# Clearing DMAs held until x has landed, and rows of a chunk issued four chunks ahead of its weights, in a fused state-space, attention and mixture-of-experts layer

## Chip, cores and metric

The kernel runs on one core of a Trainium2 chip. The metric is the device time of one execution in microseconds (us), the median of several runs.

## What is computed

32 sequences of 256 tokens with 128 features (8192 tokens) go through a layer of two halves, both with adaptive scale, shift and gate (`mod`, from a conditioning vector). Cut to what matters:

```
h = layernorm(x) * (1 + ca) + sa
x = x + ga * ssm(h)                      # conv, softplus dt, scan over 256 steps with 16 states, gate
h = layernorm(x) * (1 + cb) + sb
x = x + gb * ffn(h)
# in ffn: attention over the 32 axis, then experts
probs = softmax(ln2(h1) @ router_weight);  top_p, top_i = top_k(probs, 2)     # 8 experts, 2 per token
# each expert takes at most cap = 2560 of its (token, choice) pairs, in order
act = gelu(tokens_of_expert @ moe_w1[e])                                       # 128 -> 512
out = act @ moe_w2[e]                                                          # 512 -> 128
h1 + sum over a token's choices of top_p * out
```

## The kernel before

The whole layer is one program of blocks that run one after the other: `scan_phase`, `norm_mid`, `attention`, `experts`, `combine`. Inside a block every engine has its own instruction queue, written out by hand, and engines meet by semaphores. `wait(eng, sem, n)` waits until a semaphore has reached n, and is left out for n of 0 or less.

**The row table.** `slots` is a table in device memory, one row of 132 numbers (128 features, token number, two weights, first choice) for each place that an expert may fill. GpSimd scatters the tokens' rows into it during attention (L1099); places that nobody fills must hold blank rows, so the whole table is first overwritten with blanks. This is done by SP in `scan_phase` (L275): 74 DMAs of 528 KB from a constant in device memory to `slots`, the last in SP's queue of that block. Ahead of them stand the loads of small tensors, then x in token order into `bufH` (first 1024 columns, next 1024, the remaining 6144: `x_first`, `x_next`, `x_late`), x transposed into `bufX` (2048 columns, then 6144: `xT_early`, `xT_late`, L267 and L269), and the later weights (L271). At the block's end SP waits for weights and clearing. GpSimd is the first to wait for `x_late` (`centre(2)`, L528) and for `xT_late` (`add_skip(2)`, L587).

**The experts.** The rows are worked in N = 71 chunks of 256 rows, each of one expert. Which expert and which place in the table a chunk has is known only at run time: `tabulate` in attention puts the numbers into `expert_no` and `first_seat`, and SP reads them into registers. For chunk c the engines do:

- SP: read both registers (L1395, L1396); wait for `turned` and `weight_ready` up to c-5 (six row buffers `xr`, NX = 6); issue the rows (L1399, 132 KB); wait for `made` up to c-2 (three weight buffers, NW = 3); issue w1 and w2 of the chunk's expert (L1401, L1402, 256 KB each).
- TensorE, step n of its loop: `turn(n)` transposes the rows (L1410), `widen(n-1)` multiplies by w1 (L1418), `narrow(n-2)` by w2 (L1427) and marks `made`.
- ScalarE: gelu in two halves (L1445). VectorE: scale and shift of the transposed rows (`scale_x`, L1453), weights of the result (`scale_y`, L1481, which waits for `made`), then `weigh` of the newest chunk (L1461 to L1469, marks `weight_ready`), and a piece of the residual every second step (L1474).
- GpSimd: two indirect DMAs that store the results by token into `sums` (L1500). NY = 3 output buffers `yo`; `scale_y` waits until the one it writes has been stored.

In SP's queue the rows of chunk c+1 thus stand behind the weights of chunk c:

```python
wait(sp, turned, c - NX + 1)
wait(sp, weight_ready, c - NX + 1)
sp.dma_start(xr[c % NX][:], src[:, bass.ds(seat, 1), :, :]).then_inc(x_in[c % NX], 16)
wait(sp, made, c - NW + 1)
sp.dma_start(w1[c % NW][:], t["w1"][:, bass.ds(expert, 1), :]).then_inc(w_in[c % NW], 16)
```

Of the kernel before, what the change touches and what calls it, by code (L numbers as in the profile page):

```python
# [29 lines left out]
NE, FFN = 8, 512  # L30
CAP = -(-NT * 2 * 5 // (NE * 4))
SEAT = 256
NSEAT = (2 * NT + NE * (SEAT - 1)) // SEAT
BLANK = 8 * P
SLOTS = -(-((NE - 1) * NT + NSEAT * SEAT) // BLANK) * BLANK
# [68 lines left out]
def wait(eng, sem, value):  # L104

    if isinstance(value, int) and value <= 0:
        return
    eng.wait_ge(sem, value)


def build(nc, t):
# [11 lines left out]
    with top:  # L123
# [28 lines left out]
        norm_mid(nc, t, sb, ps, sems, E)  # L152
        attention(nc, t, sb, ps, sems, E)
        experts(nc, t, sb, ps, sems, E)
        combine(nc, t, sb, ps, sems, E)

# [22 lines left out]
def scan_phase(nc, t, sb, ps, sems, E):  # L179
# [25 lines left out]
    with ExitStack() as st:  # L205
# [51 lines left out]
        @block.sync  # L257
        def _(sp):
            xTok = t["x"].rearrange("p n d -> p (n d)")
            sp.dma_start(E.bufH[:, 0:GR], xTok[:, 0:GR]).then_inc(x_first, 16)  # L260
            sp.dma_start(E.con[:], t["con"][:, 0:CONST_COLS]).then_inc(con_in, 16)
            for dst, name in small:
                sp.dma_start(dst, t[name]).then_inc(small_in, 16)
            for dst, name in soon:
                sp.dma_start(dst, t[name]).then_inc(weights_in, 16)
            sp.dma_start(E.bufH[:, GR:2 * GR], xTok[:, GR:2 * GR]).then_inc(x_next, 16)
            sp.dma_start(E.bufX[:, 0:2 * GR], t["xT"][:, 0:2 * GR]).then_inc(xT_early, 16)  # L267
            sp.dma_start(E.bufH[:, 2 * GR:NT], xTok[:, 2 * GR:NT]).then_inc(x_late, 16)
            sp.dma_start(E.bufX[:, 2 * GR:NT], t["xT"][:, 2 * GR:NT]).then_inc(xT_late, 16)  # L269
            for dst, name in later:  # L270
                sp.dma_start(dst, t[name]).then_inc(weights_late, 16)  # L271
            rows = t["slots"][0:SLOTS, :].rearrange("(n p r) d -> n p (r d)", p=P, r=8)
            blank = t["con"][:, CONST_COLS + BLANK_AT:].rearrange("p (k x) -> p k x", k=NBLANK)
            for k in range(SLOTS // BLANK):
                sp.dma_start(rows[k], blank[:, k % NBLANK, :]).then_inc(cleared, 16)  # L275
            sp.wait_ge(weights_late, 16 * len(later))
            sp.wait_ge(cleared, 16 * (SLOTS // BLANK))
# [1084 lines left out]
def experts(nc, t, sb, ps, sems, E):  # L1362

    NX, NW, NY = 6, 3, 3
    N = NSEAT
    SUB = SEAT // P
    with ExitStack() as st:
        def many(n, name, shape, dt=F32):  # L1370
            return [sb(st, f"{name}{i}", shape, dt) for i in range(n)]

        w1, w2 = many(NW, "w1_", [P, FFN]), many(NW, "w2_", [P, 4, D])
        xr = many(NX, "exr", [P, SUB, ROW])
# [7 lines left out]
        w_in = sems(st, *[f"e_w_in{i}" for i in range(NW)])  # L1382
        x_in = sems(st, *[f"e_x_in{i}" for i in range(NX)])
# [4 lines left out]
        src = t["slots"][0:SLOTS, :].rearrange("(c j p) d -> p c j d", p=P, j=SUB)  # L1388
# [2 lines left out]

        @block.sync
        def _(sp):
            for c in range(N):
                expert = sp.value_load(E.expert_no[0:1, c:c + 1], min_val=0, max_val=NE - 1)  # L1395
                seat = sp.value_load(E.first_seat[0:1, c:c + 1], min_val=0, max_val=SLOTS // SEAT - 1)  # L1396
                wait(sp, turned, c - NX + 1)
                wait(sp, weight_ready, c - NX + 1)
                sp.dma_start(xr[c % NX][:], src[:, bass.ds(seat, 1), :, :]).then_inc(x_in[c % NX], 16)  # L1399
                wait(sp, made, c - NW + 1)  # L1400
                sp.dma_start(w1[c % NW][:], t["w1"][:, bass.ds(expert, 1), :]).then_inc(w_in[c % NW], 16)  # L1401
                sp.dma_start(w2[c % NW][:], t["w2"][:, bass.ds(expert, 1), :, :]).then_inc(w_in[c % NW], 16)  # L1402

        @block.tensor
        def _(pe):
# [210 lines left out]
```

## Time and profile before

| | us |
|---|---|
| median of three runs | 1506.69 |
| lowest and highest | 1502.92, 1507.92 |
| the profiled execution | 1509.07 |
| its span | 1507.3 |
| TensorE busy (share of the span) | 1210.2 (80%) |
| VectorE busy | 1093.8 (73%) |
| ScalarE busy | 810.7 (54%) |
| GpSimd busy | 649.6 (43%) |
| experts, first row DMA to last matmul of a chunk | about 1121 to 1459 |

The profile is one execution on the chip. A busy share is an average over the whole span, in which the blocks have different limits; the views by stretch and in order of time tell more of one block. PE is TensorE's matmuls and PEld its loads of the stationary operand, DVE is VectorE, ACT ScalarE, POOL GpSimd, SP SyncE; with a q behind the name it is the engine's instruction queue, where DMA issues show. In the names, `w<-in_w` is a weight load, `exr` the row buffers. A matmul in fp32 shows as more than one record. "PEclk" is the clock that TensorE was granted, 1.00 for 2.4 GHz and 0.50 for 1.2 GHz.

### The profile page before, as it was taken

Reading aid. Unit: us, or ns where it says so; the run is one execution under the profiler, and the core shown is the slowest. Engines: PE = TensorE matmul, PEld = TensorE weight load, DVE = VectorE, ACT = ScalarE, POOL = GpSimd, SP = SyncE. Lnnn points to the kernel's source line nnn. Section 1 sums busy time; section 2 is a strip of 40 time slices with the busy share of each in tenths; the row PEclk is TensorE's granted clock in tenths of the full one; section 3 lists DMA queues with packets and bytes.
Section 4 is the critical chain, followed back from the end, with each engine's and each line's share of the span. In section 5 each row is a group of like instructions: output and inputs, shape, how many; then the busy total and the mean of one; then the engine's idle time right before and its main releaser. Section 6 shows DMA issues by size and latency. Waiting matters only on the chain. (4 is left out here: it accounts for less than half of the span.)

```text
span 1507.3 us, 23771 instructions
## 1 busy us (share of the span) xinstructions
PE 1210.2 (80%) x8626; PEld 743.3 (49%) x8626; DVE 1093.8 (73%) x1997; ACT 810.7 (54%) x1126; POOL 649.6 (43%) x610
## 2 busy tenths in 40 slices
PE   5599999999999998885568887875308888888868
PEld 2243434343434343324445565654207777777758
DVE  5499999999999999996926788784614444444423
ACT  3788888888888887535965555431002222222210
POOL 6454555555546151202223337765743444444430
PEclk9699999999999999997868999985559999999988
DMA  9999000000000000000000001111124555555538
GB/s 352 303 325 320 23 0 0 0 1 0 0 0 1 0 1 0 0 0 0 1 2 3 3 3 37 39 49 40 52 86 133 173 178 174 171 169 176 174 111 325
DMA packets 68757, 129.24 MB, mean 86 GB/s; under 512 B 10784, under 2 KB 29376, under 8 KB 68256
## 3 DMA queue, kind: packets, MB, share of 16 engines
q1 hardware_dynamic: 57696, 105.54, 22.0%
q0 software_dynamic: 8640, 17.97, 3.4%
q10 hardware_dynamic: 2304, 4.20, 0.7%
q8 instruction: 69, 1.13, 0.3%
q14 instruction: 48, 0.39, 0.1%
HBM read 105.52 MB, written 62.16 MB: 111 GB/s over the span
## 5 line engine op out<-in xcount | busy, mean ns | idle before, releaser
L722 DVE TENSOR_TENSOR_SCAN g<-a,w 128x1024 f32<-128x1024 f32 x256 | 561.0, 2262 | 17.2 <-ACT a L455 12.9
L326 PE MATMUL yp<-g,diag_cb 128*128 128x512 f32 x1024 | 481.6, 609 | 40.5 <-DVE g L722 39.2
L326 PEld LDWEIGHTS yp<-g,diag_cb 128*128 128x128 f32 x1024 | 185.2, 191 | 326.1 <-issue 225.6
L455 ACT ACTIVATE a<-dt,A 128x1024 f32<-128x1024 f32 x256 | 287.8, 1147 | 107.3 <-DVE g L722 106.8
L1500 POOL DMA_INDIRECT sums<-eyo,etoken x142 | 136.3, 960 | 211.2 <-DVE eyo L1481 189.0
L1445 ACT ACTIVATE ehid<-e_pH 128x512 f32<-128x512 f32 x142 | 84.8, 597 | 250.0 <-PE e_pH L1418 250.0
L1481 DVE TENSOR_SCALAR eyo<-e_pY,eweight 128x128 f32<-128x128 f32 x142 | 43.3, 346 | 165.4 <-PE e_pY L1427 165.4
L556 POOL TENSOR_TENSOR u<-u,tap 128x1024 f32<-128x1024 f32 x42 | 99.2, 2361 | 129.8 <-ACT tap L406 125.9
L1099 POOL DMA_INDIRECT slots<-rows,idx x128 | 124.6, 973 | 52.7 <-issue 36.4
L1427 PEld LDWEIGHTS e_pY<-w,ehid 128*128 128x128 f32 x1136 | 140.0, 194 | 3.9
L1427 PE MATMUL e_pY<-w,ehid 128*128 128x128 f32 x1136 | 140.0, 277 | 0.0
L1418 PE MATMUL e_pH<-exT,w 128*128 128x256 f32 x568 | 137.8, 387 | 0.0
L1418 PEld LDWEIGHTS e_pH<-exT,w 128*128 128x128 f32 x568 | 104.5, 194 | 11.6
L1109 POOL TENSOR_TENSOR sc<-sc,mx 128x1024 f32<-128x1024 f32 x32 | 60.6, 1914 | 105.4 <-DVE mx L1340 105.4
L1410 PE MATMUL e_pX<-con,exr 128*128 128x128 f32 x142 | 31.2, 302 | 87.8 <-DMA exr<-slots 87.1
L306 PE MATMUL fp<-bufH,wi 128*128 128x512 f32 x128 | 67.6, 655 | 15.2 <-ACT bufH L373 9.3
L1453 DVE TENSOR_SCALAR exT<-e_pX,cols 128x256 f32<-128x256 f32 x71 | 38.2, 539 | 40.7 <-PE e_pX L1410 40.5
L1335 DVE STREAM_TRANSPOSE sc<-psL 128x2048 f32<-128x2048 f32 x16 | 37.0, 2314 | 41.2 <-PE psL L994 41.2
L1410 PEld LDWEIGHTS e_pX<-con,exr 128*128 128x128 f32 x142 | 15.2, 144 | 98.9 <-DMA exr<-slots 98.3
L580 POOL TENSOR_TENSOR bufX<-bufX,mix 128x1024 f32<-128x1024 f32 x8 | 18.9, 2357 | 97.3 <-ACT mix L446 97.1
L1123 ACT ACTIVATE kd<-psKV,con 128x256 f32<-128x256 f32 x64 | 25.1, 474 | 64.6 <-PE psKV L969 64.6
L1019 PE MATMUL psP<-ot,wpz 128*128 128x256 f32 x128 | 39.0, 458 | 24.4 <-DVE bufA L1350 24.4
(222 smaller groups left out, 1847.2 us busy)
## 6 DMA issues: line engine op xcount, KB each, us to landing
slots<-in_con SPq DMA_DIRECT2D x74, 528.0 KB, 18.7
w<-in_w SPq DMA_DIRECT2D x142, 256.0 KB, 3.0
exr<-slots SPq DMA_DIRECT2D x71, 132.0 KB, 2.6
bufH<-sums SPq DMA_DIRECT2D x8, 512.0 KB, 10.8
bufA<-sums SPq DMA_DIRECT2D x8, 512.0 KB, 12.0
out<-cfo ACTq DMA_DIRECT2D x16, 256.0 KB, 5.6
bufH<-in_x SPq DMA_DIRECT2D x1, 3072.0 KB, 13.5
bufX<-in_xT SPq DMA_DIRECT2D x1, 3072.0 KB, 20.6
```

Of the source, the lines that this page charges most:

```text
L306: i = nc.tensor.matmul(o, E.wi[:, m * P:(m + 1) * P], E.bufH[:, lo:lo + CH], start=True, stop=True)
L326: i = nc.tensor.matmul(yp[h][:, q * CH:(q + 1) * CH], E.diag_cb[:, h, n, :], g_[j % G_RING][:, q * CH:(q + 1) * CH], start=(n == 0), stop= ...
L455: nc.scalar.activation(a[j_ring(g, j)][:], dt[g % 2][:, h, :], ACT.Exp, scale=E.A[:, h, n:n + 1]).then_inc(decay_ready, 1)
L556: nc.gpsimd.tensor_tensor(u[:, h, :], u[:, h, :], tap[n % 2][:], ALU.add).then_inc(tap_added, 1)
L722: nc.vector.tensor_tensor_scan(g_[j % G_RING][:], a[j_ring(g, j)][:], w[:], 0.0, ALU.mult, ALU.add).then_inc(scanned, 1)
L1099: pool.indirect_dma_start(t["slots"], bass.IndirectOffsetOnAxis(ap=idx[q % 2][:, k, j:j + 1], axis=0), rows[q % RING][:, j, :], None).then ...
L1109: nc.gpsimd.tensor_tensor(x, x, mx[c % 2][:, at].unsqueeze(2).to_broadcast([P, HALF, S]), ALU.subtract).then_inc(shifted[h], 1)
L1410: i = nc.tensor.transpose(pX[c % 2][:, j * P:(j + 1) * P], xr[c % NX][:, j, 0:D], E.ident)
L1418: i = nc.tensor.matmul(pH[c % 2][:, f, :], w1[c % NW][:, f * P:(f + 1) * P], xT[c % 2][:], start=True, stop=True)
L1427: i = nc.tensor.matmul(pY[c % 2][:, j * D:(j + 1) * D], hid[c % 2][:, f, j * P:(j + 1) * P], w2[c % NW][:, f, :], start=(f == 0), stop=(f ...
L1445: nc.scalar.activation(hid[c % 2][:, 2 * f:2 * f + 2, :], pH[c % 2][:, 2 * f:2 * f + 2, :], ACT.Gelu).then_inc(active, 1)
L1500: pool.indirect_dma_start(t["sums"], bass.IndirectOffsetOnAxis(ap=token[c % NX][:, j:j + 1], axis=0), yo[c % NY][:, j, :], None).then_inc( ...
```

## The change

In `scan_phase` SP waits for `x_late` and `xT_late` ahead of the first clearing DMA. In `experts` SP's loop issues the rows of chunk n and then the weights of chunk n-4 (LEAD = 4), each behind the same kind of wait as before; the weight buffers go from three to four (NW) and the output buffers from three to four (NY). The six row buffers stay.

```diff
--- before.py
+++ after.py
@@ -271,6 +271,8 @@
                 sp.dma_start(dst, t[name]).then_inc(weights_late, 16)
             rows = t["slots"][0:SLOTS, :].rearrange("(n p r) d -> n p (r d)", p=P, r=8)
             blank = t["con"][:, CONST_COLS + BLANK_AT:].rearrange("p (k x) -> p k x", k=NBLANK)
+            sp.wait_ge(x_late, 16)
+            sp.wait_ge(xT_late, 16)
             for k in range(SLOTS // BLANK):
                 sp.dma_start(rows[k], blank[:, k % NBLANK, :]).then_inc(cleared, 16)
             sp.wait_ge(weights_late, 16 * len(later))
@@ -1363,7 +1365,7 @@
 
 
 
-    NX, NW, NY = 6, 3, 3
+    NX, NW, NY, LEAD = 6, 4, 4, 4
     N = NSEAT
     SUB = SEAT // P
     with ExitStack() as st:
@@ -1391,15 +1393,17 @@
 
         @block.sync
         def _(sp):
-            for c in range(N):
-                expert = sp.value_load(E.expert_no[0:1, c:c + 1], min_val=0, max_val=NE - 1)
-                seat = sp.value_load(E.first_seat[0:1, c:c + 1], min_val=0, max_val=SLOTS // SEAT - 1)
-                wait(sp, turned, c - NX + 1)
-                wait(sp, weight_ready, c - NX + 1)
-                sp.dma_start(xr[c % NX][:], src[:, bass.ds(seat, 1), :, :]).then_inc(x_in[c % NX], 16)
-                wait(sp, made, c - NW + 1)
-                sp.dma_start(w1[c % NW][:], t["w1"][:, bass.ds(expert, 1), :]).then_inc(w_in[c % NW], 16)
-                sp.dma_start(w2[c % NW][:], t["w2"][:, bass.ds(expert, 1), :, :]).then_inc(w_in[c % NW], 16)
+            for n in range(N + LEAD):
+                if (c := n) < N:
+                    seat = sp.value_load(E.first_seat[0:1, c:c + 1], min_val=0, max_val=SLOTS // SEAT - 1)
+                    wait(sp, turned, c - NX + 1)
+                    wait(sp, weight_ready, c - NX + 1)
+                    sp.dma_start(xr[c % NX][:], src[:, bass.ds(seat, 1), :, :]).then_inc(x_in[c % NX], 16)
+                if (c := n - LEAD) >= 0:
+                    expert = sp.value_load(E.expert_no[0:1, c:c + 1], min_val=0, max_val=NE - 1)
+                    wait(sp, made, c - NW + 1)
+                    sp.dma_start(w1[c % NW][:], t["w1"][:, bass.ds(expert, 1), :]).then_inc(w_in[c % NW], 16)
+                    sp.dma_start(w2[c % NW][:], t["w2"][:, bass.ds(expert, 1), :, :]).then_inc(w_in[c % NW], 16)
 
         @block.tensor
         def _(pe):
```

SP's queue at the end of its part of `scan_phase`, before:

```order
L271 DMA router<-in_router 128x8
L275 DMA slots<-in_con 128x1056 x74
L205 UNCONDITIONAL_BRANCH [waits cleared,weights_late]
```

and with the change:

```order
L271 DMA router<-in_router 128x8
L277 DMA slots<-in_con 128x1056 [waits xT_late,x_late]
L277 DMA slots<-in_con 128x1056 x73
L205 UNCONDITIONAL_BRANCH [waits cleared,weights_late]
```

The first clearing DMA has two waits more, and all 74 and the waits at the block's end stand behind them.

SP's queue in `experts` from chunk 6 on, before (exr0 are the rows of chunk 6, w1_0 and w2_0 the weights of chunk 6; a TENSOR_LOAD reads a register value; ISA rows are address work and may carry waits):

```order
L1399 ISA [waits e_weight_ready,e_turned]
L1399 DMA exr0<-slots 128x2x132
L1401 ISA [waits e_made]
L1401 DMA w1_0<-in_w1 128x512
L1402 DMA w2_0<-in_w2 128x512
L1395 TENSOR_LOAD expert_no
L1395 ISA x2
L1396 TENSOR_LOAD first_seat
L1396 ISA x2
L1399 ISA [waits e_weight_ready,e_turned]
L1399 DMA exr1<-slots 128x2x132
L1401 ISA [waits e_made]
L1401 DMA w1_1<-in_w1 128x512
```

and with the change, from the rows of chunk 8 (exr2) on, with the weights of chunk 4 (w1_0) behind them:

```order
L1398 TENSOR_LOAD first_seat
L1398 ISA x2
L1401 ISA [waits e_weight_ready,e_turned]
L1401 DMA exr2<-slots 128x2x132
L1403 TENSOR_LOAD expert_no
L1403 ISA x2
L1405 ISA [waits e_made]
L1405 DMA w1_0<-in_w1 128x512
L1406 DMA w2_0<-in_w2 128x512
L1398 TENSOR_LOAD first_seat
L1398 ISA x2
L1401 ISA [waits e_weight_ready,e_turned]
```

Before, the rows of chunk 7 (exr1) stand behind the weights of chunk 6, which wait for `e_made`. Now rows stand ahead of weights that are four chunks older, and one of the two register reads has moved between them.

## Rows read from the trace of the kernel before

**Rows 1.** The page: GB/s in 40 slices of 37.7 us; the costliest group.
```profile
GB/s 352 303 325 320 23 0 0 0 1 0 0 0 1 0 1 0 0 0 0 1 2 3 3 3 37 39 49 40 52 86 133 173 178 174 171 169 176 174 111 325
...
L722 DVE TENSOR_TENSOR_SCAN g<-a,w 128x1024 f32<-128x1024 f32 x256 | 561.0, 2262 | 17.2 <-ACT a L455 12.9
```

**Rows 2.** Busy us by stage: PE PEld DVE ACT POOL, PEclk, DMA share, GB/s.
```profile
1150.00:1175.00 25.00, 21.02 (x130) 19.21 (x130) 10.10 (x45) 5.97 (x10) 9.59 (x10) 0.93 0.52 160
...
1425.00:1450.00 25.00, 21.28 (x133) 19.33 (x132) 9.19 (x44) 5.97 (x10) 9.59 (x10) 0.93 0.51 159
...
1200.00:1450.00 250.00, 213.18 (x1406) 193.26 (x1405) 116.06 (x506) 64.52 (x108) 103.36 (x108) 0.99 0.56 172
```

**Rows 3.** The waits, 1130 to 1452 us (us in total, times, longest).
```profile
PEld e_pX L1410 <- DMA exr<-slots: 58.2, 53, 2.8
```

**Rows 4.** Order of time, 1301 to 1310 us (start, duration, operation).
```profile
1301.05 0.44 PE L1410 MATMUL e_pX<-con,exr 128*128 128x128 f32 x2 [1.30 <-DMA exr<-slots]
...
1304.86 0.44 PE L1410 MATMUL e_pX<-con,exr 128*128 128x128 f32 x2
...
1305.17 0.33 SPq L1401 DMA_DIRECT2D w<-in_w  x1
...
1305.60 0.38 SPq L1402 DMA_DIRECT2D w<-in_w  x1
...
1306.27 0.22 DVE L1469 SCALAR_TENSOR_TENSOR eweight<-exr,limit,eweight 128x2 f32<-128x2 f32 x1
...
1307.00 0.53 DVE L1453 TENSOR_SCALAR exT<-e_pX,cols 128x256 f32<-128x256 f32 x1
...
1307.33 0.38 SPq L1399 DMA_DIRECT2D exr<-slots  x1
...
1309.82 0.44 PE L1410 MATMUL e_pX<-con,exr 128*128 128x128 f32 x2 [1.01 <-DMA exr<-slots]
```

**Rows 5.** Issue to landing: rows (page), then w2 alone (source view of L1402).
```profile
exr<-slots SPq DMA_DIRECT2D x71, 132.0 KB, 2.6
...
DMA to landing us min/median/max: 2.9/3.2/5.3
```

**Rows 6.** Order of time, TensorE: narrow, turn, widen, narrow.
```profile
1178.37 1.95 PE L1427 MATMUL e_pY<-w,ehid 128*128 128x128 f32 x16
1180.15 0.38 PE L1410 MATMUL e_pX<-con,exr 128*128 128x128 f32 x2
1180.37 1.89 PE L1418 MATMUL e_pH<-exT,w 128*128 128x256 f32 x8
1182.10 1.95 PE L1427 MATMUL e_pY<-w,ehid 128*128 128x128 f32 x16
```

**Rows 7.** The same view: `turn` of chunk 2 and of chunk 70.
```profile
1131.76 0.63 PE L1410 MATMUL e_pX<-con,exr 128*128 128x128 f32 x2
...
1449.55 0.44 PE L1410 MATMUL e_pX<-con,exr 128*128 128x128 f32 x2
```

**Rows 8.** Last piece of x: issue (order of time), landing (page).
```profile
7.36 0.78 SPq L269 DMA_DIRECT2D bufX<-in_xT  x1
...
bufX<-in_xT SPq DMA_DIRECT2D x1, 3072.0 KB, 20.6
```

**Rows 9.** Order of time, GpSimd: its first read of the later x (`centre(2)`).
```profile
47.05 1.27 POOL L516 TENSOR_TENSOR mix<-bufH 128x512 f32<-128x512 f32 x1
```

**Rows 10.** Order of time, experts' start: SP's issues, TensorE's first widen.
```profile
1121.31 0.42 SPq L1399 DMA_DIRECT2D exr<-slots  x1
...
1122.37 0.38 SPq L1402 DMA_DIRECT2D w<-in_w  x1
...
1124.04 0.38 SPq L1399 DMA_DIRECT2D exr<-slots  x1
...
1128.35 3.62 PE L1418 MATMUL e_pH<-exT,w 128*128 128x256 f32 x8
```

**Rows 11.** Source view of L1500: duration ns min/median/max of GpSimd's stores.
```profile
L1500 POOL DMA_INDIRECT sums<-eyo,etoken x142: 953/960/972, 1137.1 to 1461.7; - x142
```

## The prediction

> **What bounds the kernel now.** I read the page first. Its shares are averages over stages, so I used it for the traffic by slice and the big groups [rows 1] and asked for each stage. The change touches two: the first 160 us (clearing the row table) and the experts' loop (1119 to 1459 us). For the loop I read, in this order: busy time by engine, the waits, the order of time of two chunks, and the landing times.
>
> In the loop TensorE is busy for 213 of 250 us, the others for half or less [rows 2]. The waits say what ends TensorE's gaps: 58.2 us in 53 waits, every one before the transposes of a chunk (`turn`), and every one ended by the DMA that brings that chunk's rows [rows 3]. No matmul waits for expert weights.
>
> The order of time says why [rows 4]. I call T the start of `turn` in a step, here 1304.86. SP had been held by `made`; freed as the narrow matmuls end, it issues w1 at T+0.31 and w2 at T+0.74; then it reads two registers and issues the *next* chunk's rows at 1307.33, T+2.47. They land 2.6 us later [rows 5], at about T+5.1, and `turn` starts at 1309.82, T+4.96. The other step of the pair, 1301.05 to 1304.86, took 3.81 us with no wait. So rows stand in SP's queue behind the weights of the chunk ahead, and those behind `made`: a chain of queue order, not of bandwidth.
>
> What is TensorE's step without that wait? The narrow matmuls begin 1.78 us before the next `turn`, `turn` takes 0.22 before widen, widen 1.73 before narrow [rows 6]: **3.73 us**. From chunk 2's `turn` at 1131.76 to chunk 70's at 1449.55 [rows 7] are 317.79 us for 68 steps, 4.67 each.
>
> **Part 1, the clearing held back.** Removed: nothing. Added: two waits on SP; behind them stand 74 clearing DMAs and the waits that end the block. The last x piece is issued at 7.36 and lands 20.6 us later, at 27.96 [rows 8]; the clears, queued right behind it, now go from about 28. Two questions. Does x come sooner? Its first reader outside the early pieces is GpSimd at 47.05 us, with no idle before it [rows 9], and x lands by 28 already: gain 0, even if x came at once. Is the clearing late for anybody? The DMA engines move 303 to 352 GB/s in the four slices to 151 us, 23 in the fifth [rows 1]: the table is clear by about 156. A drained queue costs at most one landing, 2.6 to 3.2 us by the rows of small DMAs [rows 5], so it is clear by 160, and the block has 561 us of scans to run [rows 1]; SP has nothing else in it. Cost 0, bounds 0 and 0 as long as that cover stands; without it the 3 us would show.
>
> **Part 2, rows four chunks ahead.** The same three DMAs and two register reads per chunk, in another order: rows(n), then weights(n-4). Rows(n) wait for `turned` and for `weight_ready` of chunk n-6. VectorE's last instruction of `weigh` ends at 1306.49, T+1.63 [rows 4], and with the 0.31 that SP needed after `made` the rows of chunk n go at T(n-5)+1.9. They are read at T(n), five steps or 18.7 us later, and land in 2.6: **the 58.2 us of waits go**. Everything else that TensorE lost in these steps is in the same difference: 68 steps now 317.8, then 68 x 3.73 = 253.6, plus 0.5 for the first, which runs at low clock. Gain 63.7. I take 3.73 and not 3.81 from the pair above, since the latter began after a wait; 68 x 0.08 = 5.4 us is that term's bound, and it leads upward in time. I take 1.4 us of it (3.75 a step): gain 62.3.
>
> Inside that gain stands the clock. The stretch 1150 to 1175 has a mean granted clock of 0.93 with a DMA wait of up to 2.8 us in it [rows 2, 3], most others 1.00; another stretch near the end reads 0.93 too. 0.93 over 25 us is 3.5 us at the 1.2 GHz level, worth 1.75 us, so 3.5 for both. I count them as gone, with the waits. The Trainium skill (TensorE: Matmul & The Clock Gate, What's actually happening) states that "the default state is throttled, and activity releases the throttle"; by that rule the dips follow the waits. Were they independent, the sum would be 3.5 us longer.
>
> **Part 3, the weights and the fourth buffer.** SP is what is late next. Weights(n-4) stand behind rows(n), which wait for `weigh`. From w2's end to the next rows are 1.29 us for two register reads [rows 10], so one costs 0.65: w1 goes at T+1.9+0.38+0.65 = T+3.0, w2 at T+3.4, and lands after 3.2 us median, 5.3 at most [rows 5]: T+6.6, at most T+8.7. With three buffers `made` would be that of chunk n-7, true only at T(n-4), and a landing of 3.2 would leave 0.0 us; with four it is that of chunk n-8, true at T(n-5), 1.9 us before rows(n) go. Widen needs them two steps on, at 2 x 3.73 + 0.22 = 7.7. Slack 1.1 us at the median; a landing over 4.3 us costs the difference, at most 1.0. I put 1 us in the sum for the odd one. NY from 3 to 4 frees nothing that anybody waits for: cost and gain 0.
>
> **Part 4, the start.** Before, rows(0) go at 1121.31, w2(0) at 1122.37, and widen(0) runs at 1128.35 (held by rows(1)) [rows 10]. Now one register read less lies ahead of rows(0): 1120.7. Five rows go before the first weights, one each 0.38 + 0.65 + 0.05 = 1.08 us: rows(4) at 1125.0, w1(0) at 1126.0, w2(0) at 1126.5, landed 3.2 to 5.3 us later, 1129.7 to 1131.8; I take 3.6: widen(0) at 1130.1, **1.7 us later** (bounds 1.3 and 3.4). Later weights follow every 2.7 us (rows to rows now 2.73 [rows 10]), faster than a step. After the last `turn` nothing changes.
>
> **Sum** against the profiled execution (1509.07, its span 1507.3 and 1.8 around it): -62.3 + 1.7 + 1 = -59.6, so 1449.5. That execution lies 2.4 us above the median of the three runs, 1506.69; put on the median it is 1447.
>
> **The others, per chunk.** VectorE after `made`: scale_x ends at 1307.53, T+2.67 [rows 4], and its product is needed at the next widen, T+3.95: fits. GpSimd: two stores of 0.96 [rows 11] and 0.30 after each, 2.52: fits. DMA: 172 GB/s at 0.56 share now [rows 2]; 172 x 4.67/3.75 = 214 at 0.70: fits, as the clearing moved over 300 [rows 1].
>
> **Rivals.**
> *Weights become the wait (12%).* For: a slack of only 1.1 us, and landings up to 5.3 seen; rows and weights now leave in one burst. Against: the median 3.2, and no more than 0.70 share. If all landed in 5.3, the step is (3.4 + 5.3 - 0.22)/2 = 4.24; 68 x 0.51 = 35 us more: 1482. Half of them late: 1465.
> The Trainium skill (DMA: Bandwidth & Descriptors, Queues, rings and completion order) adds a mechanism: the mark of completion is written only after every earlier write of that DMA engine, across its queues. So the weights could also wait for GpSimd's stores, and the time would be this rival's. No row here shows it.
> *It stays as it is (3%).* A gap of the same size opens at another wait, or rows are not ready when SP asks; about 1507. Against: no other wait ends a TensorE gap [rows 3].
> *Slower: VectorE and GpSimd take turns (3%).* If GpSimd's descriptor work and VectorE's instructions excluded each other, a chunk would need VectorE's 116.06/250 x 4.67 = 2.17 us [rows 2] plus 2.52 plus two handovers of 0.31, 5.3 us: 68 x 0.64 = 44 us more, 1552. It decides once the exclusive parts together pass 4.67. Against: 142 stores took 953 to 972 ns [rows 11] with VectorE at work beside them. The Trainium skill (SBUF — State Buffer, Who interferes with whom) calls the pair of ports that these two share an exclusive lock; the even 960 ns say that this kernel's forms hardly meet there, and by the rule alone that is the time.
>
> **How the numbers follow.** Forecast (TensorE-bound steps) 82%: 1447. Low end: 3.73 a step, start 1.3, no late weight, and a run as fast as the lowest of before (3.8 under the median): 1441. High end: dips stay (3.5), 3.81 a step (4), start 3.4, together 1456; and half of the weights late, 1465, a little over: 1468. Beyond that lies all-late and the two last rivals. Faster by over 0.3% (what a measurement here can tell) 94%; within 3%, slower 3%.
>
> **What would show it.** The DMA waits before `turn` fall from 58.2 to under 3 us; turn-to-turn 3.75; chunk 0's widen near 1130; chunk 70's `turn` near 1390; granted clock 1.00 throughout; the clears issued from 28 and landed by 160. Wrong: waits for `w` before widen over 10 us, a step over 3.9, stores over 1 us, or anything moved before 1119 us.

## The result and the profile after

| | before | changed |
|---|---|---|
| median, us | 1505.26 (4 runs) | 1453.83 (4 runs) |
| lowest and highest | 1502.92, 1507.92 | 1451.28, 1456.05 |
| the profiled execution, its span | 1509.07, 1507.3 | 1456.05, 1454.3 |

The ratio is 0.9657, with a 95% interval of 0.9632 to 0.9683: 51 us faster. The forecast was 1447 in a range of 1441 to 1468.

First the page of the changed kernel: GB/s by slice of 36.4 us, the scans, and two landing times. They answer to [rows 1, 5, 8].

```profile
span 1454.3 us, 23773 instructions
...
GB/s 323 298 323 322 107 1 0 0 1 0 0 1 0 1 0 0 0 0 0 1 1 2 3 3 6 39 37 49 42 51 54 192 212 205 209 204 210 204 118 333
...
L724 DVE TENSOR_TENSOR_SCAN g<-a,w 128x1024 f32<-128x1024 f32 x256 | 561.1, 2263 | 17.7 <-ACT a L457 13.0
...
exr<-slots SPq DMA_DIRECT2D x71, 132.0 KB, 2.3
...
bufX<-in_xT SPq DMA_DIRECT2D x1, 3072.0 KB, 21.5
```

The scans are as they were. The traffic of the first 150 us is much the same, but lower in the first slice (323 against 352 GB/s), in which SP now stands still, and higher in the fifth (107 against 23, in a slice that begins 5 us earlier). Held-back clears do not bring x sooner: its last piece lands 21.5 us after its issue, against 20.6 before. The loop's traffic is up from about 175 to about 208 GB/s. The loop's own rows land a little sooner (2.3 us against 2.6).

The waits in the loop after its first chunk (us in total, times, longest), to be read against [rows 3]:

```profile
ACT ehid L1449 <- PE e_pH L1422: 183.6, 139, 3.4
...
PEld e_pH L1422 <- DMA w<-in_w: 7.6, 13, 1.0
...
PE e_pH L1422 <- DMA w<-in_w: 4.1, 9, 0.8
```

PEld's time is the one to compare with the 58.2 us of [rows 3]. The row wait before `turn` is gone altogether: 58.2 us to 0. In its place TensorE waits 7.6 us, 13 times, before `widen`, for the weights. ScalarE still waits only for TensorE.

The busy time by stage, against [rows 2] (PE, PEld, DVE, ACT, POOL, then clock, DMA share, GB/s):

```profile
1150.00:1175.00 25.00, 24.94 (x175) 23.36 (x174) 14.12 (x62) 7.30 (x13) 11.54 (x13) 1.00 0.67 202
1140.00:1390.00 250.00, 245.50 (x1690) 229.04 (x1689) 141.62 (x616) 77.62 (x130) 124.39 (x130) 1.00 0.68 206
```

TensorE is busy for 245.5 of 250 us, and the stretch that had a granted clock of 0.93 reads 1.00, as does the whole loop from 1140 to 1390.

One chunk in order of time, against [rows 4]; T is 1242.73:

```profile
1242.73 0.38 PE L1414 MATMUL e_pX<-con,exr 128*128 128x128 f32 x2
...
1244.16 0.22 DVE L1473 SCALAR_TENSOR_TENSOR eweight<-exr,limit,eweight 128x2 f32<-128x2 f32 x1
...
1244.60 0.39 SPq L1401 DMA_DIRECT2D exr<-slots  x1
...
1245.75 0.34 SPq L1405 DMA_DIRECT2D w<-in_w  x1
1246.19 0.38 SPq L1406 DMA_DIRECT2D w<-in_w  x1
...
1246.46 0.38 PE L1414 MATMUL e_pX<-con,exr 128*128 128x128 f32 x2
```

`turn` to `turn` is 3.73 us. The last instruction of `weigh` ends at T+1.65, the rows go at T+1.87, w1 at T+3.02 and w2 at T+3.46: the four offsets of the forecast (1.63, 1.9, 3.0, 3.4) to within 0.06 us. That is this chunk; the median of chunks 12 to 59 is T+1.95 for the rows, T+3.14 for w1 and T+3.57 for w2. The landing times of w2 (min/median/max) are these, and as such they hardly differ from [rows 5], though 11 of 71 are now over 4.3 us where 5 were:

```profile
DMA to landing us min/median/max: 3.0/3.2/5.0
```

Those of w1, issued 0.44 us ahead of w2, vary much less:

```profile
DMA to landing us min/median/max: 2.8/3.0/3.4
```

What a late w2 costs shows at the one issued at 1142.85, which landed 4.6 us later:

```profile
1146.68 0.38 PE L1414 MATMUL e_pX<-con,exr 128*128 128x128 f32 x2
1147.50 1.59 PEld L1422 LDWEIGHTS e_pH<-exT,w 128*128 128x128 f32 x8 [0.69 <-DMA w<-in_w]
...
1151.12 0.38 PE L1414 MATMUL e_pX<-con,exr 128*128 128x128 f32 x2
```

This step takes 4.44 us, 0.71 more than the others, for a landing of 4.61: what counts is the part of a landing over about 3.9 us, not over 4.3 as the forecast had it.

The start of the loop, against [rows 10], and its end:

```profile
1121.13 5.03 SPq L1401 DMA_DIRECT2D exr<-slots  x5
...
1126.93 0.35 SPq L1405 DMA_DIRECT2D w<-in_w  x1
...
1127.38 0.38 SPq L1406 DMA_DIRECT2D w<-in_w  x1
...
1130.66 3.78 PE L1422 MATMUL e_pH<-exT,w 128*128 128x256 f32 x8 [5.36 <-DMA w<-in_w]
...
1134.24 0.63 PE L1414 MATMUL e_pX<-con,exr 128*128 128x128 f32 x2
...
1134.66 2.93 PE L1422 MATMUL e_pH<-exT,w 128*128 128x256 f32 x8
...
1139.21 0.38 PE L1414 MATMUL e_pX<-con,exr 128*128 128x128 f32 x2
```

```profile
1397.18 0.38 PE L1414 MATMUL e_pX<-con,exr 128*128 128x128 f32 x2
```

Rows 0 to 4 go at 1121.13 and after, w1 of chunk 0 at 1126.93, and `widen(0)` runs at 1130.66 instead of 1128.35. From chunk 2's `turn` (1134.24) to chunk 70's (1397.18) are 262.94 us for 68 steps: a mean of 3.87 us (median 3.73) against 4.67. The last `turn` comes at 1397.2, where the forecast said near 1390.

The last loads of x and the first clearing DMA on SP:

```profile
7.36 0.60 SPq L269 DMA_DIRECT2D bufX<-in_xT  x1
...
11.17 0.44 SPq L271 DMA_DIRECT2D router<-in_router  x1
28.90 35.10 SPq L277 DMA_DIRECT2D slots<-in_con  x28
```

SP now stands still from 11.6 to 28.9 us. The last clear is issued at 147.3 (138.8 before), and these are the stretches in which the DMA traffic ends:

```profile
164.00:166.00 2.00, 2.00 (x6) 0.85 (x5) 2.00 (x2) 2.00 (x2) 0.41 (x1) 1.00 0.04 17
166.00:170.00 4.00, 4.00 (x16) 2.04 (x15) 4.00 (x3) 4.00 (x7) 4.00 (x2) 1.00 0.00 0
```

The share is 0.04 between 164 and 166 and 0 after: the last clearing packet ends at 165.4 us, 9 us later than before (156.4), not by 160.

### The profile page after: what moved, and what is told of

Read it like the earlier page. It is cut to its first block and busy times, and to the rows that moved or that the text cites. A ratio compares the mean times of both kernels' runs of the same rounds, so it can differ in the third digit from the quotient of the medians.

```text
span 1454.3 us, 23773 instructions
## 1 busy us (share of the span) xinstructions
PE 1199.6 (82%) x8626; PEld 740.6 (51%) x8626; DVE 1092.6 (75%) x1997; ACT 810.4 (56%) x1126; POOL 649.1 (45%) x610
## 5 line engine op out<-in xcount | busy, mean ns | idle before, releaser
L1414 PE MATMUL e_pX<-con,exr 128*128 128x128 f32 x142 | 28.0, 280 | 35.8 <-DMA exr<-slots 35.8
L308 PEld LDWEIGHTS fp<-bufH,wi 128*128 128x128 f32 x128 | 25.8, 207 | 51.8 <-issue 30.0
## 6 DMA issues: line engine op xcount, KB each, us to landing
bufH<-sums SPq DMA_DIRECT2D x8, 512.0 KB, 10.4
bufX<-in_xT SPq DMA_DIRECT2D x1, 3072.0 KB, 21.5
```

Source lines behind the costliest of these rows:

```text
L308: i = nc.tensor.matmul(o, E.wi[:, m * P:(m + 1) * P], E.bufH[:, lo:lo + CH], start=True, stop=True)
```

## Experiments

All are timed beside the kernel before on the same chip. The question after the result: the gain came through the row waits, as forecast, but two parts of the change, the order and the fourth weight buffer, both act on that chain, and the new wait for weights needed an owner.

**The hold alone.**

```diff
             blank = t["con"][:, CONST_COLS + BLANK_AT:].rearrange("p (k x) -> p k x", k=NBLANK)
+            sp.wait_ge(x_late, 16)
+            sp.wait_ge(xT_late, 16)
             for k in range(SLOTS // BLANK):
```

> Only the two waits ahead of the clearing; the experts' loop as before. Theory (the hold is free): 1505 us, ratio 1.000 within 0.003; clears issued from about 28, landed by 160, scan waits and the row waits before `turn` (58 us) unchanged. Rival (part of the 51 us comes from x landing undisturbed, or the later end of the clearing costs): 1500 or less, or 1509 or more, with a difference that shows before 700 us.

Measured: 1501.79 us against 1502.42, ratio 0.9994 (0.9972 to 1.0016). The waits of its loop, 1128 to 1442 us:

```profile
PEld e_pX L1412 <- DMA exr<-slots: 54.0, 42, 2.3
```

The row waits stand (54.0 us). The hold does nothing to the time: 0 within 0.3%. In this execution the last clearing packet ended at 157.7 us.

**The order alone**, with three weight and three output buffers and no hold (the diff is against the changed kernel).

```diff
-            sp.wait_ge(x_late, 16)
-            sp.wait_ge(xT_late, 16)
...
-    NX, NW, NY, LEAD = 6, 4, 4, 4
+    NX, NW, NY, LEAD = 6, 3, 3, 4
```

> The new issue order (LEAD 4) alone, with three weight and three output buffers and no hold. Theory (rows no longer stand behind `made`, but weights wait for narrow(n-7), which ends one step before their widen, so w2 lands at T+3.9 against a need at T+3.95): row waits under 3 us, waits for w of 15 to 30 us, most of them after the landings of over 4 us; 1462 to 1478 us. Rival (the order is all, the fourth buffer does nothing): 1454 us with 8 us of waits for w.

Measured: 1462.16 us, ratio 0.9738 (0.9722 to 0.9754). The waits for weights after the first chunk:

```profile
PEld e_pH L1420 <- DMA w<-in_w: 11.5, 17, 1.2
PE e_pH L1420 <- DMA w<-in_w: 7.6, 12, 1.0
```

No row wait is left, so the order alone breaks the chain, for 40 of the 51 us. But the weights are late more often than in the whole change (17 times, 11.5 us, against 13 and 7.6). The time lies at the low edge of what was expected and the waits below it (11.5, not 15 to 30): a landing at the median, with no slack by the sum, costs almost nothing. From chunk 2's `turn` at 1133.85 to chunk 70's at 1402.36 are 268.5 us, 5.6 more than in the change, and 3.9 of them are the longer waits.

**The fourth weight buffer alone**, in the old order, without the hold and with three output buffers.

```diff
-    NX, NW, NY = 6, 3, 3
+    NX, NW, NY = 6, 4, 3
```

> The old order (weights of chunk c ahead of rows of chunk c+1) with a fourth weight buffer; no hold, three output buffers. Theory (the chain was `made` with three buffers): SP's wait is for a narrow one step earlier, rows land at T+5.1 of 7.5 us and weights at T+3.9 of 7.7, so neither waits; no rows ahead of the first weights: 1443 to 1448 us, faster than the whole change. Rival (rows must leave ahead of the weights, the order being the gain): row waits of 25 us or more stay, 1475 us or more.

Measured: 1442.21 us, ratio 0.9611 (0.9594 to 0.9628): 60 us faster than before with one number changed, and faster than the whole change. All waits in its loop after the first chunk:

```profile
ACT ehid L1445 <- PE e_pH L1418: 175.0, 138, 2.3
POOL sums L1500 <- DVE eyo L1481: 122.8, 68, 21.7
DVE eyo L1481 <- PE e_pY L1427: 102.8, 68, 3.5
POOL sums L1500 <- issue: 20.7, 67, 0.6
DVE exT L1453 <- PE e_pX L1410: 2.5, 1, 2.5
PEld e_pX L1410 <- issue: 0.2, 1, 0.2
```

No engine waits for a DMA. Two steps of it in order of time:

```profile
1241.22 0.38 PE L1410 MATMUL e_pX<-con,exr 128*128 128x128 f32 x2
...
1241.98 0.39 SPq L1402 DMA_DIRECT2D w<-in_w  x1
...
1243.72 0.39 SPq L1399 DMA_DIRECT2D exr<-slots  x1
...
1244.95 0.38 PE L1410 MATMUL e_pX<-con,exr 128*128 128x128 f32 x2
...
1248.68 0.38 PE L1410 MATMUL e_pX<-con,exr 128*128 128x128 f32 x2
```

The rows still stand behind the weights (T+2.50), the order of [rows 4] is unchanged. But SP's wait for `made` is for a narrow one step earlier, so the rows issued at 1243.72 serve a `turn` at 1248.68 and not the one at 1244.95.

**The whole change with seven row buffers** (and three output buffers; this diff and the following are against the changed kernel).

```diff
-    NX, NW, NY, LEAD = 6, 4, 4, 4
+    NX, NW, NY, LEAD = 7, 4, 3, 4
```

> The whole change with seven row buffers instead of six (output buffers three). Theory (in the change the weights are late because they stand behind rows(n), which wait for weigh of chunk n-6, so that w2 leaves at T+3.4 with 1.1 us to spare): rows now wait for chunk n-7, w2 leaves a whole step sooner, waits for w after the first chunk fall from 7.6 to under 1 us, step 3.73: 1445 to 1449 us. Rival (the late landings of w2 themselves are the cause, whatever the lead): waits for w stay at 7 us or more, 1453 us.

Measured: 1445.52 us, ratio 0.9619 (0.9601 to 0.9638). The rest of its waits after the first chunk, with no row for w among them:

```profile
DVE exT L1457 <- PE e_pX L1414: 7.5, 1, 7.5
PEld e_pX L1414 <- issue: 0.2, 1, 0.2
```

Its `turn` and the issue of w2 in one step:

```profile
1241.88 0.38 PE L1414 MATMUL e_pX<-con,exr 128*128 128x128 f32 x2
...
1242.66 0.38 SPq L1406 DMA_DIRECT2D w<-in_w  x1
```

With rows waiting for chunk n-7 instead of n-6, the row wait no longer holds the weights behind it. They leave as soon as `made` lets them: w2 at T+0.78 instead of about T+3.5, 6.9 us ahead of its `widen`. That is 2.7 us sooner and not the whole step expected, and they are never late. So the waits for w in the change depend on what stands ahead of the weights in SP's queue.

The experiment does not show that this slack alone does it, since the late landings are shorter here too: 1 of 71 w2 loads took over 4.3 us, against 11 of 71 in the change.

**LEAD 1 and LEAD 3** in the whole change.

```diff
-    NX, NW, NY, LEAD = 6, 4, 4, 4
+    NX, NW, NY, LEAD = 6, 4, 4, 1
```

> The whole change with LEAD 1 instead of 4: rows of chunk n, then weights of chunk n-1. Theory (weights are late only because they stand behind rows(n), which wait for weigh(n-6), when they belong to chunk n-4): weights of n-1 then wait for `made` of chunk n-5, later than the rows ahead of them, and leave at T+0.3 with 3.7 us to spare; only two rows ahead of the first weights, so widen(0) runs 5.9 us after the first issue instead of 9.5: no waits for w after the first, 1440 to 1444 us. Rival (a long lead is what takes the row waits away): row waits of 10 us or more come back, 1455 us or more.

> The whole change with LEAD 3 instead of 4. Theory: weights of n-3 wait for `made` of chunk n-7, which ends at T(n-4), after the rows ahead of them have gone at T(n-5)+1.9; w2 leaves at T(n-4)+0.7 and has 3.7 us to spare, so the 7.6 us of waits for w go, and the start is one row issue (1.1 us) shorter: 1443 to 1448 us. Rival (the waits for w follow from rows and weights leaving in one burst and the late landings): 1453 us, 7 us of waits.

Measured: LEAD 1 1443.32 us, ratio 0.9611 (0.9581 to 0.9641); LEAD 3 1444.88 us, ratio 0.9622 (0.959 to 0.9654). Neither has a wait for rows or weights after the first chunk; the mean step is 3.74 and 3.73 us. The first `widen` still waits for its weights (PEld's idle time), 2.1 us with LEAD 1, 4.7 with LEAD 3 and 5.8 in the change. LEAD 4 is the one value, of 0, 1, 3 and 4, at which six row buffers make the weights late. With LEAD 1 and LEAD 3 w2 goes at T+0.78, as with seven row buffers.

**LEAD 0, and the change again**, on one chip. LEAD 0 is the old order with hold and four buffers of each kind.

```diff
-    NX, NW, NY, LEAD = 6, 4, 4, 4
+    NX, NW, NY, LEAD = 6, 4, 4, 0
```

> The whole change with LEAD 0: hold, four weight and four output buffers, but each chunk's rows right ahead of its own weights, as before. Theory (the fourth buffer is what breaks the chain; the lead of four costs 8 us of waits for w and 3 us at the start): as fast as the fourth buffer alone, ratio 0.961 (0.959 to 0.963), no wait of TensorE for rows or w after chunk 1. Rival (hold or output buffers took those 10 us): ratio as of the whole change, 0.965 or more.

> The whole change once more, beside LEAD 0 on the same chip, unchanged. Theory: ratio 0.966 to 0.969, some 8 to 12 us above LEAD 0, with 6 to 9 us of waits for w in the loop after the first. Rival (the difference between the two came from the chips of the two jobs): within 3 us of LEAD 0.

Measured: LEAD 0 1442.56 us, ratio 0.9624 (0.9601 to 0.9647); the change 1453.61 us, ratio 0.9692 (0.9669 to 0.9715). The change's waits for w, in its loop after the first chunk:

```profile
PEld e_pH L1422 <- DMA w<-in_w: 6.1, 12, 0.9
```

LEAD 0 has no such wait, and its w2 lands in at most 4.3 us:

```profile
DMA to landing us min/median/max: 3.0/3.2/4.3
```

So with the buffers there, the lead of four costs 11 us. Waits for w are 6.1 of them in this run, and the start most of the rest: the mean step is 3.84 against 3.74 us, and from `turn(0)` to `turn(2)` go 10.4 us against 6.8.

**More instructions for TensorE**, in a single execution. It repeats a semaphore wait that is already true.

```diff
                 pe.wait_ge(w_in[c % NW], 32 * (c // NW + 1))
-                pe.wait_ge(xT_ready, c + 1)
+                for _ in range(17):
+                    pe.wait_ge(xT_ready, c + 1)
```

> The whole change with sixteen more (already true) semaphore waits in TensorE's queue per chunk, no other work. Theory (w2 lands late, 4.0 us or more, when a packet of the instruction queue q8, which carries TensorE's instructions, lands in its time): more instructions per chunk mean more such packets, one per about 3.6 chunks instead of 4.7, and as many more late landings, 18 to 20 of 71 instead of 14, each beside a packet. Rival (the late landings have another rhythm, of SP's own queue or of device memory, and fell beside the packets by chance): still every 4.7 chunks, no longer beside the packets. If the waits take TensorE time the step grows and the time says nothing; it is the landings that count.

The loads of w2 in the change do not land late at random. Of the 71 loads, 14 took 4.0 us or more. This is the DMA view of the change over one of these, w2 issued at 1142.85 and landed 4.6 us later, and then over the next 13.5 us, in which none was late (queue: packets, MB, share of 16 engines):

```profile
q1 hardware_dynamic: 619, 0.71, 52.1%
q0 software_dynamic: 94, 0.19, 13.1%
q8 instruction: 1, 0.02, 1.3%
q14 instruction: 1, 0.01, 0.4%
```

```profile
q1 hardware_dynamic: 1945, 2.46, 58.8%
q0 software_dynamic: 194, 0.40, 9.4%
```

A packet of the instruction queue q8 moved in the first stretch and none in the second. In windows of 1 us, q8 moved something in 15 of them between 1135 and 1399 us, one every 18.0 us or 4.7 chunks, and 13 of the 14 late loads had one in their time. The 13 waits for w are those of these 13 loads. In the kernel with more waits (568 more instructions by the page) the packets come every 15.4 us or 4.0 chunks, and of the 35 w2 loads whose landing is recorded 7 were late, 15 to 16 us or twice that apart, six of them with a packet that starts in their time and the seventh issued while one was moving. The rhythm follows TensorE's instruction count, which speaks against the rival; its numbers were off (4.0 chunks and not 3.6, and 7 of 35 late is the same share as 14 of 71). The time of this one execution, 1453.19 us, is that of the change.

A packet in a load's time is not enough to make it late. In the change w1 too had one in its time in 14 chunks, and took at most 3.2 us in them. And in the kernels in which w2 goes at T+0.78 (LEAD 0, LEAD 3, seven row buffers) nearly all packets start within 0.9 us of w2's issue, before or after, and w2 lands in at most 4.3 us. In the change its packets start 0.3 to 2.7 us after the issue, and 13 of 15 such loads take 4.1 to 5.0 us. So those kernels took away the waits in two ways at once, more slack and shorter landings, and no run separates the two.

## Why the prediction held, and where it missed

- **What bounds.** Right. The row wait ended every gap of TensorE, and it was a chain of queue order: both kernels that break it alone, at either of its two links, lose all 58 us of it.
- **The step without the wait, 3.73 us.** Right: 3.73 in the change where nothing is late, and the 1.4 us added for a slower one was not needed. The dips of the clock went with the waits: in the loop the granted clock falls to the 1.2 GHz level twice before (at 1153 and 1437 us) and once with the hold alone (at 1422), the two kernels that have the row waits, and in no kernel without them after the first full step.
- **The hold, 0.** Right: 0.9994. Its cover, the scans behind the clearing, stood. But the clears ended at 165 us and not by 160: the 3 us for a drained queue was too little, and only the cover kept that from mattering.
- **The weights, 1 us "for the odd one".** This is the term that was mis-sized, and it is where the forecast and the result part: 7.6 us were measured. Two things in it were off. The part of landings beyond the slack was taken from a median and a maximum: counted in the kernel before, 5 of 71 loads of w2 took over 4.3 us, 3.7 us in total beyond it. And the slack was put at 4.3 us where about 3.9 were there: w2 left at T+3.57 in the median, not T+3.4, and the loads of `widen`'s stationary operand start 0.1 us ahead of its matmuls (1151.23 against 1151.34 in the step after the one shown). In the change 14 of 71 loads took 4.0 us or more, and TensorE waited up to 1.0 us for each of 13.
- **The start, 1.7 us.** 2.3 us for `widen(0)` (1130.66 against 1128.35), since w1(0) left at 1126.93 and not 1126.0: the loop's first issue came 0.4 us later in this execution, and the next four rows and the first weights followed at 1.16 us each, not 1.08. The first full step, half at the 1.2 GHz level, took 4.97 us, 1.2 over the rest, where 0.5 was allowed.
- **The sum.** The span forecast was 1507.3 - 59.6 = 1447.7, the measured one 1454.3, 6.6 more: +0.8 until `turn(2)`, +6.4 from there to `turn(70)`, -0.6 behind it. The 6.4 are +6.6 for the weights, +0.7 for the first full step, -1.4 for the step time, and 0.5 that stay open.
- **The range.** Its high end was not a full sum: 1456 with half of the 35 us for late weights on top is 1473, not 1468. The 1552 of the last rival is counted on the profiled execution; on the median it is about 1550. Neither bears on the result.
- **What was missed in the reasoning.** The part on the weights noted the fourth buffer as a help to the weights only. By the same offsets it moves `made` one step earlier for the rows too, 5.1 us of path in 7.5: the order of the queue need not change. The forecast priced the parts together and so did not see that, with the buffer there, the lead of four has a negative worth: 11 us. It is the distance of four that costs and not the new order as such, since LEAD 1 and LEAD 3 have no wait.
- **Rivals.** Weights as the wait is what happened, in small: 7.6 us, not 35. VectorE and GpSimd did not take turns: GpSimd's stores kept a median of 957 ns with both engines busier per microsecond, and the step is TensorE's. What the Trainium skill says (SBUF — State Buffer, Who interferes with whom) of an exclusive pair of ports showed nowhere here as a longer store (952 to 964 ns in the change).

The best version found is the old order with a fourth weight buffer: 1442.21 us, ratio 0.9611 (0.9594 to 0.9628). LEAD 0, 1 and 3 and the seven row buffers cannot be told from it by these runs; it is the one with the smallest edit.

## What to carry to other kernels

When a load arrives late though DMA engines are idle half the time, write down what stands ahead of it in its issuing queue and which semaphore holds that; then price each link alone, since either a buffer or an order may break the chain, and the second cure on top of the first can cost. A prefetch distance puts young loads in front of old ones: compare what the two wait for, and keep the distance short enough that the load in front is not the one released last. For a slack near the landing time, count how many landings lie beyond it instead of taking the median, and expect the count itself to move when the loads move in time: here 5 of 71 over 4.3 us became 11.

## Of the hardware, not expected

- In the change a load of w2 (256 KB) landed over a microsecond later when a packet of the instruction queue moved in its time (13 of 15 such loads took 4.1 to 5.0 us, mostly about 4.5, against a median of 3.2), about once in 4.7 chunks. That the packet delays the load was not shown, only that they coincide and that the rhythm follows TensorE's instructions. The Trainium skill (DMA: Bandwidth & Descriptors, Queues, rings and completion order) offers a mechanism: a completion mark lands only after every earlier write from that DMA engine, across its queues. The trace does not bear it out plainly: the late w2 landed 1.5 to 2.4 us after the packet had ended, and w1 was not late with a packet in its time (at most 3.2 us). No run separates this from shared bandwidth.
- GpSimd's stores landed after 2.3 us (median) in the change, with the DMA share at 0.68; before it was 3.2 us, at a share of 0.56. No run here tells why.
- Before the loop these edits change nothing but the hold, yet the loop's first `turn` fell anywhere from 1120.7 to 1127.0 us in the profiled executions. Differences of a few microseconds between kernels are better read from the step than from one total.
